# Attention on one core: score, maximum and projection jobs take three pairs of PSUM banks in turn, and the loops turn once for eight bodies

### What is the reference?

```python
x = x + 0.5 * ffn(layernorm(x), ...)
x = x + attn(layernorm(x), W_Q, W_K, W_V, W_out, b_out)
x = x + 0.5 * ffn(layernorm(x), ...)

def attn(resid, W_Q, W_K, W_V, W_out, b_out):      # 4 x 1024 x 128, 16 heads of 64
    q, k, v = (einsum('bsd,dhk->bshk', resid, W) for W in (W_Q, W_K, W_V))
    scores = einsum('bqhc,bshc->bhqs', q, k) / sqrt(64)
    scores = where(causal_mask, -1000000.0, scores)
    z = einsum('bhqs,bshc->bqhc', softmax(scores), v)
    return einsum('bqhc,chd->bqd', z, W_out) + b_out
```

### What does the change do?

All jobs of two banks are put in one list of 27 in TensorE's order, and job n takes pair n mod 3 of (`sc[0]`, `sc[1]`, `wide`). Before it writes, a job waits for the job three places ahead of it to be evicted: by the exponential if that was a score, by VectorE if it was a maximum, Q, O or K. So a score may now wait for VectorE, and a maximum for ScalarE; Q, O and K stay on `wide`. The order of work on each engine is the same. Beside that, the two nested loops (4 by 2 turns, four bodies each) become one loop of 4 turns with eight bodies each, on all engines.

```diff
+        JOBS = ("S2", "S3", "Q", "M0", "S4", "M1", "S5", "M2", "M3", "S6", "M4", "S7", "M5", "M6", "S8", "M7", "S9", "M8",
+                "M9", "S10", "M10", "S11", "M11", "O", "S0", "S1", "K")
+        banks = (sc[0], sc[1], wide)
+        assert len(JOBS) % 3 == 0 and all(JOBS.index(x) % 3 == 2 for x in ("Q", "O", "K"))
+
+        def banks_of(x):
+            return banks[JOBS.index(x) % 3]
...
             def maximum(u, i):            # VectorE
...
-                    nc.vector.tensor_reduce(out, wide[:, :, 0:w], AX_X, ALU.max, negate=True).then_inc(wide_free, 1)
+                    bank = wide if u is None else banks_of(f"M{i}")
+                    nc.vector.tensor_reduce(out, bank[:, :, 0:w], AX_X, ALU.max, negate=True).then_inc(wide_free, 1)
...
             def exponential(u, s):        # ScalarE
...
-                nc.scalar.activation(Pr[s % NPR][:, :, 0:w], sc[s % 2][:, :, 0:w], ACT.Exp,
+                nc.scalar.activation(Pr[s % NPR][:, :, 0:w], banks_of(f"S{s}")[:, :, 0:w], ACT.Exp,
                                      scale=SCALE).then_inc(p_ready, 1)
...
+            def banks_free(u, x):         # TensorE
+
+
+                n = JOBS.index(x)
+                last = JOBS[n - 3]
+                if last[0] == "S":
+                    pe.wait_ge(p_ready, u * NS + (int(last[1:]) + 1 + (NS if n >= 3 and last in ("S0", "S1") else 0)))
+                else:
+                    pe.wait_ge(wide_free, wide_count(u, int(last[1:]) if last[0] == "M" else "Q0" if last == "Q" else last))
...
             def project_K(u, s, u1, first="K0"):
                 pe.wait_ge(w_free, u1 + 1)
-                use(wide_count(u, first), wide_free)
+                if u is None:
+                    use(wide_count(u, first), wide_free)
+                else:
+                    banks_free(u, "K")
...
             def maximum(u, s, i):         # TensorE
...
-                banks = sc[1] if odd else wide
-                if not odd:
+                at = (sc[1] if odd else wide) if u is None else banks_of(f"M{i}")
+                if u is not None:
+                    banks_free(u, f"M{i}")
+                elif not odd:
                     use(wide_count(u, i), wide_free)
...
             def scores(u, s, slot, rows):
...
                 if not isinstance(u, int):
-                    pe.wait_ge(p_ready, u * NS + (s - 1))
-                outs = [sc[s % 2][:, a, 0:w] for a in range(2)]
+                    banks_free(u - (s < 2), f"S{s}")
+                outs = [banks_of(f"S{s}")[:, a, 0:w] for a in range(2)]
...
             def output(u, s):
...
-                use(output_count(u), wide_free)
+                if isinstance(u, int):
+                    use(output_count(u), wide_free)
+                else:
+                    banks_free(u, "O")
...
             with pe.Fori(0, B) as b:      # the same on every engine
-                with pe.Fori(0, NP // 4) as ppq:
-                    for turn in range(4):
-                        j = turn % 2
-                        u = b * NP + ppq * 4 + turn
+                for turn in range(NP):
+                    j = turn % 2
+                    u = b * NP + turn
```

More of the change, by code:

```diff
@@ L994, in _ @@
             with sp.Fori(0, B) as b:
-                with sp.Fori(0, NP // 4) as ppq:
-                    for turn in range(4):
-                        j = turn % 2
-                        u = b * NP + ppq * 4 + turn
[L999 to L1004, removed]
+                for turn in range(NP):
+                    j = turn % 2
+                    u = b * NP + turn
+                    sp.wait_ge(w_free, u + 3)
+                    weights(bass.ds((u + 3) % NP, 1))
+                    sp.wait_ge(one_ready, one_count(u, "V1"))
+                    batch_x(bass.ds(batch_of(u + 2 + j) * S, S))
             sp.wait_ge(w_loaded, 32 * (B * NP + 3))
@@ L1033, in _ @@
             with pool.Fori(0, B) as b:
[L1034 to L1056, removed]
+                for turn in range(NP):
+                    j = turn % 2
+                    u = b * NP + turn
+                    for s, (k, kt) in enumerate(steps):
+                        w = begins(k, kt)[1]
+                        new, old = Pr[s % NPR][:, :, 0:w], pacc[k][:, :, CH - w:CH]
+                        pool.wait_ge(p_ready, u * NS + (s + 1))
+                        if s == 0:
+                            pool.wait_ge(one_ready, u * len(ONE) + len(FIRST_ONE))
+                            pool_copy(nc, g, old, new).then_inc(padd_ready, 1)
+                        elif s == N1:
+                            pool.wait_ge(one_ready, one_count(u, "sum0"))
+                            pool_copy(nc, g, old, new).then_inc(padd_ready, 1)
+                        else:
+                            pool.wait_ge(padd_ready, u * NS + (s + NPR))
+                            nc.gpsimd.tensor_tensor(old, old, new, ALU.add).then_inc(padd_ready, 1)
+                        if s == 3:
+                            split(u + 2, j)
         @block.vector
@@ L1194, in _ @@
             with dve.Fori(0, B) as b:
[L1195 to L1226, removed]
+                for turn in range(NP):
+                    j = turn % 2
+                    u = b * NP + turn
+                    low(u, "Q1", 1 - j)
+                    low(u, "Q0", 1 - j)
+                    maximum(u, 0)
+                    maximum(u, 1)
+                    inverse_sum(u, 0, 0, 1 - j)
+                    maximum(u, 2)
+                    inverse_sum(u, 0, 1, 1 - j)
+                    maximum(u, 3)
+                    inverse_sum(u, 0, 2, 1 - j)
+                    maximum(u, 4)
+                    maximum(u, 5)
+                    maximum(u, 6)
+                    maximum(u, 7)
+                    maximum(u, 8)
+                    maximum(u, 9)
+                    maximum(u, 10)
+                    maximum(u, 11)
+                    add_output(u)
+                    inverse_sum(u, 1, 0, j)
+                    inverse_sum(u, 1, 1, j)
+                    inverse_sum(u, 1, 2, j)
+                    low(u, "K0", j)
+                    low(u, "K1", j)
                 row_stats(nc, g, ((b + (B - 1)) % B) * ST, ST)
@@ L1343, in _ @@
             with act.Fori(0, B) as b:
[L1344 to L1378, removed]
@@ new lines, in _ @@
+                for turn in range(NP):
+                    j = turn % 2
+                    u = b * NP + turn
+                    exponential(u, 2)
+                    exponential(u, 3)
+                    high(u, "Q1", 1 - j)
+                    high(u, "Q0", 1 - j)
+                    log_sum(u, 0)
+                    exponential(u, 4)
+                    exp_sum(u, 0)
+                    exponential(u, 5)
+                    exponential(u, 6)
+                    exponential(u, 7)
+                    max_rows(u, j, 0)
+                    take_values(u, (turn // 2 + 1) % 2, 0, 2 * j)
+                    exponential(u, 8)
+                    exponential(u, 9)
+                    take_values(u, (turn // 2 + 1) % 2, 1, 2 * j + 1)
+                    take(u, 1, j)
+                    exponential(u, 10)
+                    exponential(u, 11)
+                    max_rows(u, 1 - j, 1)
+                    log_sum(u, 1)
+                    exponential(u + 1, 0)
+                    exp_sum(u, 1)
+                    exponential(u + 1, 1)
+                    high(u, "K0", j)
+                    high(u, "K1", j)
+                    take(u, 0, j)
@@ L1453, in maximum @@
                 for a, h in enumerate(HEAD):
-                    last = mm(banks[:, a, 0:w], QH[s][h, t * P:(t + 1) * P], KH[s][h, half * CH:half * CH + w], start=True,
+                    last = mm(at[:, a, 0:w], QH[s][h, t * P:(t + 1) * P], KH[s][h, half * CH:half * CH + w], start=True,
                               stop=not diagonal)
@@ L1458, in maximum @@
                         for a, h in enumerate(HEAD):
-                            last = mm(banks[:, a, w - P:w], (g.ident_b, g.ident_s)[i][h, :], (g.mask, g.mask_s)[i][h, :],
+                            last = mm(at[:, a, w - P:w], (g.ident_b, g.ident_s)[i][h, :], (g.mask, g.mask_s)[i][h, :],
                                       start=False, stop=i == 1)
@@ L1479, in scores @@
                         for a, h in enumerate(HEAD):
-                            mm(sc[s % 2][:, a, 0:P], (g.mask, g.mask_s)[i][h, :], (g.ident_b, g.ident_s)[i][h, :],
+                            mm(banks_of(f"S{s}")[:, a, 0:P], (g.mask, g.mask_s)[i][h, :], (g.ident_b, g.ident_s)[i][h, :],
                                start=False, stop=False)
@@ L1499, in values @@
                 for a, h in enumerate(HEAD):
-                    last = mm(zp[h, q0 - CH * k:CH], Vs[turn // 2][:, kt, turn % 2 * P + a * C:turn % 2 * P + (a + 1) * C], Pr[s % NPR][:, a, 0:w],
+                    last = mm(zp[h, q0 - CH * k:CH], Vs[turn // 2 % 2][:, kt, turn % 2 * P + a * C:turn % 2 * P + (a + 1) * C], Pr[s % NPR][:, a, 0:w],
```

(78 more changed lines are left out.)

### What does the profiler show before the change?

How to read it: one execution, slowest core, us unless ns; L and a number is a source line. 1 busy time by engine, 2 the same in 40 slices (tenths; PEclk the granted TensorE clock), 3 DMA queues, 4 the chain that set the end, 5 groups by cost and what they waited for, 6 DMA issues and landing times. The chain is left out here.

```text
span 1929.8 us, 33413 instructions
## 1 busy us (share of the span) xinstructions
PE 1629.4 (84%) x11568; PEld 1083.4 (56%) x11568; DVE 1060.1 (55%) x1584; ACT 962.4 (50%) x1539; POOL 1052.1 (55%) x797
## 2 busy tenths in 40 slices
PE   4757995499999999999999999999999985919992
PEld 4535774355555556555555555655555555717771
DVE  5544664755545555555555555555555555616663
ACT  4535883354445444444544544444444444807881
POOL 1572665066655655665665565566566540753663
PEclk9887998589999999999999999999999995959996
DMA  7484673340010010001001001000100100334765
GB/s 228 127 261 154 216 235 96 99 152 29 26 48 25 29 44 29 28 26 48 28 27 48 25 29 47 25 29 25 47 26 29 47 25 23 113 96 156 226 208 140
DMA packets 107917, 160.12 MB, mean 83 GB/s; under 512 B 20452, under 2 KB 83305, under 8 KB 100096
## 3 DMA queue, kind: packets, MB, share of 16 engines
q1 hardware_dynamic: 97792, 141.08, 22.6%
q0 software_dynamic: 9984, 16.96, 2.6%
HBM read 82.59 MB, written 44.38 MB: 66 GB/s over the span
## 5 line engine op out<-in xcount | busy, mean ns | idle before, releaser
L1052 POOL TENSOR_TENSOR pacc<-pacc,Pr 128x768 f32<-128x768 f32 (+3 forms) x320 | 548.8, 1715 | 252.6 <-ACT Pr L1284 237.3
L1284 ACT ACTIVATE Pr<-sc 128x1024 f32<-128x1024 f32 (+3 forms) x386 | 309.4, 810 | 340.4 <-PE sc L1487 340.4
L1078 DVE TENSOR_REDUCE halves<-wide 128x2 f32<-128x1024 f32 (+3 forms) x260 | 266.3, 1024 | 180.9 <-PE wide L1459 118.5
L1500 PE MATMUL zp<-Pr,Vs 128*64 128x512 f32 (+3 forms) x1536 | 290.1, 498 | 0.0
L442 POOL DMA_INDIRECT expert_rows<-yall,ring x184 | 185.2, 1007 | 174.5 <-DVE yall L600 131.3
L571 DVE TENSOR_TENSOR act_l<-act_f,act_h 128x512 fp32r<-128x512 f32 x248 | 171.3, 691 | 155.4 <-ACT act_f L693 155.4
L43 POOL TENSOR_TENSOR pacc<-Pr,ones_g 128x1024 f32<-128x1024 f32 x64 | 121.2, 1893 | 211.3 <-ACT Pr L1284 211.3
L1454 PE MATMUL wide<-KH,QH 64*128 64x512 f32 (+3 forms) x780 | 165.9, 422 | 53.7 <-DVE halves L1078 46.6
L436 POOL DMA_INDIRECT sorted_rows<-rows,slot_i x128 | 130.8, 1022 | 124.9 <-issue 81.2
L1500 PEld LDWEIGHTS zp<-Pr,Vs 128*64 128x64 f32 x1536 | 93.1, 136 | 145.1 <-issue 124.1
L1454 PEld LDWEIGHTS wide<-KH,QH 64*128 64x128 f32 x780 | 73.1, 184 | 176.8 <-DVE halves L1078 107.2
(11 more groups left out here) (206 smaller groups left out, 3309.5 us busy)
## 6 DMA issues: line engine op xcount, KB each, us to landing
wslot<-split_weights SPq DMA_DIRECT2D x47, 1026.5 KB, 5.5
xbh<-xh_g SPq DMA_DIRECT2D x33, 512.0 KB, 3.0
xbl<-xl_g SPq DMA_DIRECT2D x33, 512.0 KB, 3.6
ring<-sorted_rows SPq DMA_DIRECT2D x46, 260.0 KB, 5.6
split_weights<-wslot SPq DMA_DIRECT2D x9, 1024.0 KB, 6.7
sorted_rows<-ring SPq DMA_DIRECT2D x4, 1495.0 KB, 11.7
sorted_rows<-empty SPq DMA_DIRECT2D x1, 5980.0 KB, 19.4
yall<-in_L_ffn_W SPq DMA_DIRECT2D x16, 256.0 KB, 6.6
```

Source lines behind the costliest of these rows:

```text
L1052: nc.gpsimd.tensor_tensor(old, old, new, ALU.add).then_inc(padd_ready, 1)
L1078: nc.vector.tensor_reduce(out, wide[:, :, 0:w], AX_X, ALU.max, negate=True).then_inc(wide_free, 1)
L1284: nc.scalar.activation(Pr[s % NPR][:, :, 0:w], sc[s % 2][:, :, 0:w], ACT.Exp, scale=SCALE).then_inc(p_ready, 1)
L1500: last = mm(zp[h, q0 - CH * k:CH], Vs[turn // 2][:, kt, turn % 2 * P + a * C:turn % 2 * P + (a + 1) * C], Pr[s % NPR][:, a, 0:w], start=fi ...
```

### How long did it take before?

| | |
|---|---|
| median of 3 runs | 1928.07 us (1927.22 to 1930.15) |
| the profiled execution: own time / span | 1931.88 us / 1929.8 us |
| TensorE (PE) busy | 1629.4 us, 84% |
| VectorE / ScalarE / GpSimd busy | 1060.1 / 962.4 / 1052.1 us (55% / 50% / 55%) |
| PE busy, window 1000 to 1100 us (attention) | 94.85 of 100 us, granted clock 1.00 |
| VectorE / ScalarE / GpSimd busy there | 56.20 / 45.77 / 60.41 of 100 us |
| DMA share there | 0.10 |

### What did the forecast say?

The prediction took TensorE as the attention's limit, its idle time as what counts: 36 us from bank waits plus 7 from loop turns, less 2 for new waits, so 1928 - 41 = 1887 us, range 1877 to 1904.

### Did it help?

The kernel now needs 2.3% less time.

| | before | changed |
|---|---|---|
| median (range) | 1929.11 us (1927.22 to 1931.78) | 1887.05 us (1880.67 to 1887.61) |
| ratio, 95% interval | | 0.9773 (0.9749 to 0.9798) |
| span of the profiled execution | 1929.8 us | 1885.6 us |

The kernel is 42 us faster, 2.3%.

The account below looks back on a forecast made before the run.

Parts of the forecast that it names:

- That TensorE is the limit and its waits are what counts: In the attention, TensorE is busy 94.85 of 100 us, no other engine passes 61, so its idle time counts.
- The banks' gain: Maximum jobs on three pairs: 36 of 39.7 us of waits gained, 2 us taken off for new short waits.
- The removed term: TensorE's 106 waits of a maximum job for VectorE to empty the one wide pair: 39.7 us, 36 counted as gained.
- The returned term: New waits after the change: VectorE may give back a few tenths per body, and 2 us come off the sum.
- the tightest case of a maximum: Maximum behind a score's exponential, which ends at 1006.75; the maximum starts at 1007.59, so even 0.8 us earlier it would not wait.
- a few tenths per body: VectorE, busiest beside the first six maximum jobs of a body, may give back this much of the gain.
- The way in which the prediction said it could end slower: Scores hang on VectorE's queue, maxima on ScalarE's: 32 x 1.5 = 48 us eat the gain, 1935 us; chance of slower 0.03.
- The loop turns: Loop turns of the attention fall from 8 to 4; at 1.74 us a stall, four fewer give 7 us.
- The wait of K for the output job's eviction: K's 6.4 us of waiting in the attention stay, since K follows O as before.

### Why the time came out where the prediction put it

The prediction said 1887 us, 41 us less; 1887.05 us were measured, 42 less. The direction and the mechanism were right; that the sum came out to within 1 us is luck, as three of its terms were off and made up for each other.

In what follows S0 to S11 are the score steps of a body, which ScalarE's exponential empties, M0 to M11 the maximum jobs, which VectorE's reduction empties. Each now waits for the job three places ahead in the list of 27. A plain body is one without a loop turn.

**Main cause: the three pairs of banks.** TensorE, the limit in the attention, no longer waits for the maximum job before, on the one pair they shared, to be emptied. With the banks alone changed, and the loops as before, the kernel took 1889.24 us against 1932.88 (ratio 0.9776, 0.9753 to 0.9799), 43.6 us less, and each plain body took 35.3 us in place of 36.56. That is 1.29 us in 31 intervals, 40 us. The other 3.6 us are about what its loop turns cost less in the profiled execution (12.7 us in seven, against 17.2 before), in which TensorE's clock happened not to fall behind them. With the loop alone changed it took 1925.08 us (ratio 0.9964, 0.9947 to 0.998), at bodies as long as before.

**That TensorE is the limit and its waits are what counts: right.** Its work is the same 11568 matmuls in the same order, VectorE, ScalarE and GpSimd stay below 60% busy over the span, and in all variants the time follows the length of TensorE's body and of its loop turns.

**The banks' gain, put at 36 less 2 us: near in sum (40 us measured), wrong in both of its terms.** The prediction took the recorded idle time of the maxima, 39.7 us, as all there was to win, and about 6 us as the sum of what would come back. By the time from the start of each job to the start of the next, at least 2.2 us a body were removed, 31 x 2.2 = 68 us, and at least 0.9 us a body came back, 28 us. Two errors cancelled.

- The removed term was too small because the profile's idle times understate a TensorE wait. M1 was recorded with 0.40 us idle, but the start-to-start time fell from 0.79 to 0.23 us, so it cost 0.56. M10 had no idle recorded and cost 0.28 us.
- The returned term was too small because the search for new waits looked in one place. The prediction took the maximum M5 behind S6's exponential as the tightest case of a maximum and said that it would not wait. M5 did not wait (the score step S7 ahead of it takes 1.20 us before and 1.22 after), but it was not the tightest: M8 waits for S8's exponential, 0.17 us recorded in each body, 5.0 us in all. And the prediction did not go through the scores that now hang on VectorE. S5 waits for M0's reduction (0.30 us a body by starts) and S7 for M3's (0.48 us). For S5 and M8 the emptying engine was free and began at once (VectorE had been idle for 1.20 us, ScalarE for 1.13), so these waits are a price of three pairs. At S7 a step of VectorE's inverse sums stood in the way as well; the prediction named VectorE beside M0 to M5, and priced it at "a few tenths per body". With M3's reduction put ahead of this step and nothing else altered, S7's recorded wait of 11.8 us vanished, the body fell from 35.27 to 35.02 us and the kernel from 1884.9 to 1878.13 us on the same chip. About half of S7's wait, 0.23 us a body, stayed, without being recorded as idle.

The way in which the prediction said it could end slower, 1.5 us a body of new waits across the engines, was thus real in kind: at least 0.9 us came. It was outweighed by 2.2 us removed. (The prediction words it as 1.5 us "more than is removed", but its 1935 us adds 48 us to the forecast of 1887, so that it stands for 1.5 us beside what is removed.)

**The loop turns, put at four fewer times 1.74 us, 7 us: the count was right, the price of one was mis-sized.** Eight stretches of code have seven turns between them and four have three, so four turns fell away, as said. But the turns are not alike. The four that went, those of the inner loop, stalled for 6.2 us in all, 1.55 each; the three between batches, which stayed, for 6.0 us before and 7.0 after. So the recorded stalls fell by 5.2 us. Fewer turns saved 7.8 us with the old banks and 4.3 us with the new ones by the medians, 5.7 us by the profiled executions of the kernel before and the changed one. A turn also costs more than its recorded stall when TensorE's clock falls behind it, 3.4 to 6.0 us in all against 1.3 to 2.3 where the clock held; that this is what made the saving 7.8 in one pair and 4.3 in the other was not shown.

**The wait of K for the output job's eviction, said to stay: right.** 6.4 us before and 5.3 after.

### What carries over to other kernels?

When one engine is the limit and its jobs take a buffer that another has to empty, sum the waits from the start of one job to the start of the next, not from the idle times: here these showed 39.7 of at least 68 us. When buffers are shared by jobs with different emptying engines, list every job with the one it will wait for, and set the end of that one's eviction (with the other work ahead of it in that engine's queue) against the job's start. Of 27 such pairs four had a recorded wait here: K, which waited before too, and the three new ones. Two of these hang on VectorE, and moving one step of its queue took away half of the largest. A stretch of nested loops has turns of more than one price, so take the price from the turns that will go.

### What was not expected of the hardware?

**A loop turn costs more than its stall, because TensorE's clock can fall behind it.** The changed kernel at one of its turns (windows: TensorE and its loads, VectorE, ScalarE, GpSimd busy; then the granted clock, DMA share, GB/s):
```profile
960.00:968.00 8.00, 4.82 (x37) 3.03 (x35) 6.06 (x14) 3.50 (x6) 2.62 (x2) 0.95 0.04 6
968.00:972.00 4.00, 3.96 (x22) 3.19 (x23) 0.00 (x0) 1.62 (x2) 0.67 (x1) 0.50 0.04 10
972.00:976.00 4.00, 4.00 (x18) 1.86 (x16) 1.38 (x2) 1.19 (x2) 3.84 (x4) 0.74 0.00 0
976.00:980.00 4.00, 3.80 (x36) 2.35 (x36) 2.32 (x4) 2.94 (x4) 1.59 (x2) 1.00 0.14 37
```
Its timeline there:
```profile
968.03 0.79 PE L1495 MATMUL sc<-QH,KH 64*128 64x512 f32 x2 [3.01 <-issue]
968.62 0.63 PE L1497 MATMUL sc<-QH,KL 64*128 64x512 f32 x2
```
Within the 3.01 us of idle the granted clock begins to fall, and it is 0.50, the lower of its two levels (1.2 of 2.4 GHz), for some 6 us behind them (0.50 from 968 to 972 us, 0.74 on average from 972 to 976). The same matmul pair takes 0.63 us in place of 0.40. The turn cost 5.8 us, nearly twice its stall. With the banks alone changed, a turn with a stall of 1.97 us kept the clock:
```profile
970.00:974.00 4.00, 4.00 (x30) 2.81 (x32) 1.53 (x6) 2.72 (x4) 1.67 (x1) 1.00 0.01 4
```
It cost 2.1 us. Before the change, a stall of 1.88 us was followed by a clock of 0.57 over the next 4 us and cost 3.5 us in all, and one of 1.91 us cost 2.0 us. So the length of the stall alone does not decide it. The same turn of the changed kernel cost 1.3 us in one execution (stall 1.18 us, clock held) and 4.5 in another (stall 3.02 us, clock at 0.63 over the next 4 us). Such turns are one source of the spread between executions; how much of it they make was not measured. The Trainium skill, "TensorE: Matmul & The Clock Gate", section "Part 1: The HAM clock gate (the "warmup" mystery)", says that the array's clock is halved unless recent activity has released it; the 0.50 right behind the idle stretch agrees.

**The stall itself** depends on which loop turns. With nested loops of four bodies the eight inner turns of two kernels stalled for 1.3 to 1.9 us (1.5 on average) and the six between batches for 1.9 to 2.2 us (2.0 on average). With one loop of eight bodies a turn stalled for 1.2 to 3.2 us (2.0 to 2.4 on average in four executions), and differed by up to 1.8 us at the same place from one execution to the next. So more than half of what looks like a dearer turn in a longer loop (2.3 against 1.7 us on average) is that the cheap ones are gone. The cause of the stall was not tested. The Trainium skill, "Runtime: NRT & Kernel Launch", section "Instruction fetch mechanics", says that a taken branch to code outside of what is prefetched must fetch it before going on; stalls at the loop turns and nowhere else in the loop are what that would look like.
